# The second attention's joined weights made inside the loop, by ScalarE, and a reordered prologue

**Profiler page.** The page is one execution under the profiler, slowest core; times in us unless marked ns, Lnnn a source line. Parts: engine busy times, 40 slices in busy tenths (PEclk is TensorE's granted clock), DMA queues, the critical chain, the costliest instruction groups (busy, mean ns, idle before and its releaser), DMA issues. The chain is left out here.

```text
span 273.4 us, 3855 instructions; the slowest of 8 cores (267.8 to 273.4 us)
## 1 busy us (share of the span) xinstructions
PE 241.1 (88%) x1189; PEld 187.3 (69%) x1189; DVE 198.9 (73%) x501; ACT 119.1 (44%) x332; POOL 97.6 (36%) x168
## 2 busy tenths in 40 slices
PE   6799969998968989979899889699949989799894
PEld 5796866676848847659477567388818767568673
DVE  5138863386987959899879899874975699974550
ACT  0046221345525458555564584417333644262511
POOL 9100620102623144345434365570774246230200
PEclk9669999999996899999979999858985999999999
DMA  4999600101010010010100000000000000000000
GB/s 52 309 283 322 192 1 2 40 0 40 4 40 0 1 39 4 0 40 2 24 18 0 22 0 0 19 0 4 0 0 0 4 0 4 19 0 20 2 19 19
DMA packets 10676, 10.56 MB, mean 39 GB/s; under 512 B 1824, under 2 KB 10016, under 8 KB 10656
## 3 DMA queue, kind: packets, MB, share of 16 engines
q1 hardware_dynamic: 10368, 10.27, 13.0%
q10 hardware_dynamic: 288, 0.05, 0.1%
HBM read 9.79 MB, written 0.52 MB: 38 GB/s over the span
## 5 line engine op out<-in xcount | busy, mean ns | idle before, releaser
L1135 PE MATMUL ps<-vo,pT 128*128 128x256 f32 (+1 forms) x200 | 47.5, 385 | 1.0 <-ACT pT L558 1.0
L1135 PEld LDWEIGHTS ps<-vo,pT 128*128 128x128 f32 (+1 forms) x200 | 37.3, 194 | 8.4 <-issue 4.0
L930 DVE SCALAR_TENSOR_TENSOR xbc<-raw,cols,xbc 128x128 f32<-128x128 f32 x96 | 38.7, 418 | 1.1 <-ACT xbc L661 1.1
L1118 PE MATMUL ps<-qk,xT 128*128 128x462 f32 (+1 forms) x96 | 37.1, 508 | 0.6 <-DVE qk L979 0.6
L1156 PEld LDWEIGHTS ps<-hnT,w_in 128*128 128x128 f32 x180 | 25.8, 222 | 6.9 <-ACT hnT L652 5.3
L436 POOL TENSOR_SCALAR st<-st 128x1 f32<-128x1 f32 x24 | 5.6, 233 | 66.0 <-ACT junk L595 31.0
L1156 PE MATMUL ps<-hnT,w_in 128*128 128x128 f32 x180 | 27.6, 311 | 1.7 <-ACT hnT L652 1.4
L1118 PEld LDWEIGHTS ps<-qk,xT 128*128 128x128 f32 x96 | 17.9, 191 | 13.3 <-issue 11.0
L552 ACT ACTIVATE sc<-sc 128x462 f32<-128x462 f32 (+1 forms) x32 | 16.4, 526 | 23.8 <-DVE sc L755 23.4
L508 POOL TENSOR_TENSOR bc_part<-raw,cols 128x128 f32<-128x128 f32 (+1 forms) x24 | 12.3, 514 | 25.3 <-ACT xbc L661 24.0
L755 DVE TENSOR_TENSOR sc<-ps,mx 128x462 f32<-128x462 f32 (+1 forms) x32 | 17.9, 559 | 2.3
(11 more groups left out here) (174 smaller groups left out, 484.7 us busy)
## 6 DMA issues: line engine op xcount, KB each, us to landing
w_in<-in_in_proj SPq DMA_DIRECT2D x1, 1288.0 KB, 19.0
wk<-in_Wk SPq DMA_DIRECT2D x4, 256.0 KB, 7.8
wqT<-in_WqT SPq DMA_DIRECT2D x2, 512.0 KB, 9.6
xT<-in_xT SPq DMA_DIRECT2D x8, 128.0 KB, 2.2
wv<-in_Wv SPq DMA_DIRECT2D x1, 1024.0 KB, 10.8
wo<-in_Wo SPq DMA_DIRECT2D x1, 1024.0 KB, 15.0
xb<-in_x SPq DMA_DIRECT2D x8, 128.0 KB, 2.2
w_out<-in_out_proj SPq DMA_DIRECT2D x1, 512.0 KB, 13.5
```

The costliest lines, as they stand in the source:

```text
L930: i = dve.scalar_tensor_tensor(x, raw[:, j, k - 1:k - 1 + P], cw[:, j, k - 1:k], x, ALU.mult, ALU.add)
L1118: pe.matmul(ps[g][:, 0:w], xT[:, k, :], qk0[:, k, h0 * SK:h0 * SK + w], start=(k == 0), stop=False)
L1135: m = pe.matmul(acc, pT[0:rows, k, :], vo[0:rows, k * D:(k + 1) * D], start=(k == 0), stop=(k == len(kts) - 1))
```

**Starting point.**

| | before |
|---|---|
| time, median of 3 runs | 273.75 us (272.9 to 284.98) |
| profiled execution's own time | 275.09 us |
| its span, slowest core (all cores) | 273.4 us (267.8 to 273.4) |
| TensorE (PE) busy | 241.1 us, 88% |
| VectorE (DVE) busy | 198.9 us, 73% |
| ScalarE (ACT) busy | 119.1 us, 44% |
| GpSimd (POOL) busy | 97.6 us, 36% |

**Computes.**

```python
x = _L0_xattn_ref(x, ctx, ctx, mask, Wq, bq, Wk, bk, Wv, bv, Wo, bo, gamma, beta)   # 16 heads, layer norm
h = _mamba2_block(x, ...)             # in_proj, conv, scan, gate, out_proj
def _cross_attention(x, enc, pad_mask, ln_w, ln_b, Wq, Wk, Wv, Wo):
    xn = _ln(x, ln_w, ln_b)
    q = (xn @ Wq).reshape(b, Lq, N_HEADS, dh)
    k = (enc @ Wk).reshape(b, Lk, N_HEADS, dh)
    v = (enc @ Wv).reshape(b, Lk, N_HEADS, dh)
    scores = jnp.einsum('bqhd,bkhd->bhqk', q, k) * np.float32(1.0 / np.sqrt(dh))
    scores = jnp.where(pad_mask[:, None, None, :], jnp.float32(-1000000000.0), scores)
    p = jax.nn.softmax(scores, axis=-1)
    ctx = jnp.einsum('bhqk,bkhd->bqhd', p, v).reshape(b, Lq, D)
    return x + ctx @ Wo
```

**Modification.** The four query joins (`QK1_FILL` and on) and the three value joins (`VO1_FILL` and on) are taken out of the prologue. TensorE does two query joins each in iterations 2 and 3 and one value join each in iterations 4, 5 and 6, in banks 6 and 7; all seven are moved by ScalarE. `project_bc`, which writes bank 7, waits for the moves. In the prologue `in_proj` is loaded behind the four small weights instead of ahead of them, VectorE makes the operands `vz0` and `kz1` ahead of the sums and the normalizing of tile 0, and the warm-up has 10 products instead of 6.

```diff
-WARM_UP = 6
+WARM_UP = 10
 BY_DVE = set(range(KT_FILL, QK_FILL)) | {VT_FILL, VT_FILL + 1, KT1_FILL} | {
-    n for first, last in ((QK_FILL, VT_FILL), (VO_FILL, FILLS)) for n in range(first, last) if n % 2}
+    n for first, last in ((QK_FILL, VT_FILL), (VO_FILL, FILLS)) for n in range(first, last) if n % 2 and n < QK1_FILL}
+LATE = {2: [(QK1_FILL, 7), (QK1_FILL + 1, 6)], 3: [(QK1_FILL + 2, 7), (QK1_FILL + 3, 6)],
+        4: [(VO1_FILL, 7)], 5: [(VO1_FILL + 1, 7)], 6: [(VO1_FILL + 2, 7)]}
+def late_until(i):
+    return sum(len(LATE[k]) for k in LATE if k < i)
...
             sp.dma_start(wo[:, :, :], rows("Wo")).then_inc(ld_wo, 16)
-            sp.dma_start(w_in[:, :, :], rows("in_proj")).then_inc(ld_win, 16)
             for w, name in enumerate(("Wv1", "Wo1", "Wk1", "Wq1T")):
                 sp.dma_start(wl1[:, w], rows(name)).then_inc(ld_l1, 16)
+            sp.dma_start(w_in[:, :, :], rows("in_proj")).then_inc(ld_win, 16)
... ScalarE
+            def late_move(at, i):
+                for k, (n, bank) in enumerate(LATE.get(i, ())):
+                    if k == at:
+                        act.wait_ge(late_mm, late_until(i) + k + 1)
+                        for dst, src in fill_views(n):
+                            e = act.copy(dst, src)
+                        e.then_inc(late_moved, 1)
-            steps = [(conv_silu, 3), (h_square, 2), (s0_exps_first, 0), (hn_move, 2), (s0_exps_rest, 0),
+            steps = [(conv_silu, 3), (late_move_first, 0), (h_square, 2), (s0_exps_first, 0), (hn_move, 2), (late_move_second, 0), (s0_exps_rest, 0),
-            moves(range(QK1_FILL, VO1_FILL))
-            moves(range(VO1_FILL, FILLS))
... VectorE
-            run_steps(FIRST, steps, whole_only, {next_state})
+            s0_shift_first(0)
+            s0_shift_rest(0)
             dve.wait_ge(zeroed, 3)
             for n, (j0, j1) in enumerate(J_SPLIT, VT_FILL):
...
             e.then_inc(pro_dve, 1)
+            s0_sums(0)
+            s0_norm(0)
             moves(range(VO_FILL, QK1_FILL))
             s0_shift_first(1)
-            moves(range(QK1_FILL, VO1_FILL))
-            moves(range(VO1_FILL, FILLS))
             s0_shift_rest(1)
... TensorE
+            def late_fill(at, i):
+                for k, (n, to) in enumerate(LATE.get(i, ())):
+                    if k == at:
+                        pe.wait_ge(raw_moved[1], i - 2)
+                        pe.wait_ge(raw_moved[0], i - 2)
+                        pe.wait_ge(late_moved, late_until(i - 1))
+                        if n < VO1_FILL:
+                            j, c = divmod(n - QK1_FILL, KD)
+                            pe.matmul(fill_bank(n)[:, 0:4 * SK], wl1[:, 3, j, c * P:(c + 1) * P], kz1[:, j, :],
+                                      start=True, stop=True).then_inc(late_mm, 1)
+                        else:
+                            join_values(VO1_FILL, KT1, vz1, wl1[:, 1], VZ1_STEP, [2 * (n - VO1_FILL)], late_mm)
             def project_bc(t):
+                pe.wait_ge(late_moved, late_until(t + 3))
-            steps = [(turn_xn, 5), (mix, 4), (scores0, 0), (turn_probs0, 1), (turn_hn, 2), (add_state, 4),
+            steps = [(turn_xn, 5), (mix, 4), (late_fill_first, 0), (scores0, 0), (turn_probs0, 1), (late_fill_second, 0), (turn_hn, 2), (add_state, 4),
             run_steps(SECOND, steps[:early], whole_only, carried_only)
             moved(KT1_FILL)
-            for j in range(KD):
-                for k in range(KD):
-                    n = QK1_FILL + j * KD + k
-                    pe.matmul(bank(n)[:, 0:4 * SK], wl1[:, 3, j, k * P:(k + 1) * P], kz1[:, j, :],
-                              start=True, stop=True).then_inc(pro_mm, 1)
             moved(VT1_FILL)
-            join_values(VO1_FILL, KT1, vz1, wl1[:, 1], VZ1_STEP)
-            for n in (FILLS - 2, FILLS - 1):
+            for n in (QK1_FILL - 2, QK1_FILL - 1):
                 moved(n)
```

More of the change, by code:

```diff
@@ L312, in build @@
         x2_eps, y0_eps, h_eps = sem("x2_eps"), sem("y0_eps"), sem("h_eps")
-        zeroed = sem("zeroed")
+        zeroed, late_mm, late_moved = sem("zeroed"), sem("late_mm"), sem("late_moved")
         mix_ready = [sem("mix_ready0"), sem("mix_ready1")]
+        late_bank = {n: ps[b] for fills in LATE.values() for n, b in fills}
         def fill_bank(n):
-            return ps[FILL_BANKS[n % len(FILL_BANKS)]]
+            return late_bank[n] if n in late_bank else ps[FILL_BANKS[n % len(FILL_BANKS)]]
         def turned(dst, kts, n, pair):
@@ L687, in u_move, with late_move_first, late_move_second @@
                     act.activation(uT[:, k, :], u_ps[:, k * P:(k + 1) * P], ACT.Copy, scale=gw[:, k:k + 1]).then_inc(uT_ready, 1)
+            def late_move(at, i):
[5 more added lines that the diff above has]
+                        e.then_inc(late_moved, 1)
+            def late_move_first(i):
+                late_move(0, i)
+            def late_move_second(i):
+                late_move(1, i)
             def moves(fills):
@@ L1072, in bank @@
             def bank(n):
-                if n >= len(FILL_BANKS):
+                if len(FILL_BANKS) <= n < QK1_FILL:
                     moved(n - len(FILL_BANKS))
@@ L1093, in join_queries, with join_values @@
                 m.then_inc(pro_mm, 1)
-            def join_values(first, kts, values, w, step):
+            def join_values(first, kts, values, w, step, pairs=None, done=pro_mm):
                 width = step - P
-                for pair in range(0, len(kts), 2):
+                for pair in pairs or range(0, len(kts), 2):
                     dst = bank(first + pair // 2)
@@ L1106, in join_values, with late_fill_first, late_fill_second @@
                                           start=(j == blocks[0]), stop=(j == blocks[-1]))
-                    m.then_inc(pro_mm, 1)
+                    m.then_inc(done, 1)
+            def late_fill(at, i):
[10 more added lines that the diff above has]
+                            join_values(VO1_FILL, KT1, vz1, wl1[:, 1], VZ1_STEP, [2 * (n - VO1_FILL)], late_mm)
+            def late_fill_first(i):
+                late_fill(0, i)
+            def late_fill_second(i):
+                late_fill(1, i)
             def scores0(t):
```

**Estimate beforehand.** The prediction took TensorE, busy for 88% of the span, to bound the kernel, with VectorE close behind outside the prologue. Sum: 273.75 - 7.1 - 2.5 + 1.1 + 1.0 + 0.2 = 266.5 us, between 262 and 271.5.

**After the run.** Faster: a run takes 3.6% less time than it did.

The changed kernel takes 264.15 us (median; 263.62 to 264.78) where the kernel before takes 273.79: a ratio of 0.9644, 95% interval 0.9598 to 0.969, so 9.6 us faster by the medians. The profiled execution's slowest core spans 262.5 us against 273.4.

A forecast was written before the change was run, and what follows sets the result against it.

The forecast's parts named there:

- The joins leave the prologue: Prologue: four query joins and the second attention's value joins, 2.24 and 2.75 us of TensorE in a row, leave the path.
- They cost 2.1 us in the loop: Loop: iteration 2's two joins add 1.1 us, ScalarE's copies about 1 us; joins of iterations 3 to 6 vanish waiting for hn.
- these terms of the forecast: Joins' move: 2.24 and 2.75 us leave the prologue; 1.1 us for iteration 2 and 1.0 us for copies come back.
- TensorE packed denser might be granted less clock: Later in the kernel: one more low-clock stretch costs 5 us, giving about 276 us; slower by over 2% had chance 0.03.
- The wait for vz, 2.1 us, is all on the path since the loads have landed: Prologue, first join of values: TensorE's 2.11 us wait for VectorE's vz should go with the new order of operands.
- The order of loads gives nothing: Prologue: no term in the sum for the loads' order; the loads were taken to have landed by then.
- The longer warm-up gives 2.5 us: Prologue start: 20 warm-up instructions instead of 12 close a 2.94 us gap; an earlier clock rise was counted as 2.5 us.
- The prologue's two terms: Prologue: the removed wait for vz, 2.11 us, and the longer warm-up's earlier clock, 2.5 us.
- the delay of the longer warm-up: Prologue start: the 20 warm-up instructions take about 7.8 us and delay the work by 0.2 us.

**Why the time fell within the range, and which steps were off.**

The changed kernel took 264.15 us, 9.6 less than before. The main cause is the place of the seven joins: with the rest of the change kept and only the joins and their copies put back into the prologue the kernel took 270.99 us, a ratio to before of 0.9854 instead of 0.9644, 5.7 us (give or take 2). The other 4.0 us are the prologue's (the same ratio, 0.9854), and there the landing of the small weights, the four of the second attention, is the step on which the rest hangs. Below, hn is the normalized tile that VectorE hands to TensorE once in each iteration, and vz the operand that it makes for the first join of values.

- **The joins leave the prologue, 5.0 us on the path.** Right. The stretch from tile 1's scores to tile 2's fell from 16.0 to 11.2 us on every core, with one join of iteration 2 already in it.
- **They cost 2.1 us in the loop: 1.1 for the first two, 1.0 for ScalarE's copies, nothing for the others.** The first part came: with all seven joins made once more in the loop, beside those in the prologue, TensorE started on hn of iteration 2 at 22.6 us behind the start of tile 1's scores instead of 21.6. The copies were mis-sized; no row had priced them. The next stretch, from hn to hn, grew by 0.3 us (16.8 against 16.5 or 16.6 on most cores) where ScalarE made them, and by nothing where the joins were only repeated. That the later joins would vanish in the wait for hn was right: from iteration 4 to 6 hn came every 17.5 and 17.6 us with and without joins, since VectorE, 15.7 us at work in each and 1.1 us waiting for GpSimd, sets the pace, and in iteration 5 TensorE's wait for hn fell from 1.68 to 0.38 us. What was missing is a gain: the stretches from iteration 3 to 4 and from 6 to 7 shrank by 0.7 and 0.5 us in the mean of the cores, by the clock. So behind tile 1's scores the joins' move won 5.0 us (217.2 us to the end against 222.2) where these terms of the forecast give 2.9. And with 5 us of repeated joins added, of which nothing was used, the same way took 221.8 us against 222.2.
- **TensorE packed denser might be granted less clock.** The opposite. The mean granted clock of the cores rose from between 0.925 and 0.949 to between 0.948 and 0.987. In iteration 6 the wait of 1.8 us for hn was followed by the lower level on 14 of the 24 cores without joins in the loop (three kernels; from tile 6's scores to tile 7's 20.7 or 20.8 us, the rest 19.3 or 19.4); with joins in the loop that wait was 1.3 us, and it was followed by the lower level on none of 36 cores (four kernels, and four cores of a fifth; 18.9 on all). In iteration 3 it fell on all of the 24, and with joins the stretch stayed at 18.4 to 18.7 us on 14 of these 36. Why on these and not on the others isn't settled.
- **The wait for vz, 2.1 us, is all on the path since the loads have landed.** This step failed. It held for cores 0 and 3 (2.11 and 2.21 us), and core 0 was the only one that was read. On the other six TensorE waited for the small weights; on core 1 it stood 6.11 us for them, and in the 12 us around and behind the wait's end the granted clock was 0.66. With the order of operands alone undone the changed kernel lost 1.0 us (0.9682 against 0.9644), with overlapping intervals.
- **The order of loads gives nothing.** Left out of the sum, and wrong. With in_proj ahead of the small weights again, and nothing else undone, the changed kernel lost 5.1 us (0.983 against 0.9644), and tile 1's scores began at 45.5 us, as in the kernel before, although warm-up and operands were the new ones.
- **The longer warm-up gives 2.5 us.** Its mechanism was right, and its size, taken alone, was not seen. The first projection took 7.08 us on the slowest core of before and 3.69 on that of the changed kernel, and this is what the Trainium skill says in "TensorE: Matmul & The Clock Gate", "What's actually happening": TensorE's default is the throttled state and activity releases it. But most cores of before had the early clock already, 18.9 to 20.4 us at tile 0's scores against 22.1 to 24.4 on three, and those ran into the wait for the small weights. With the warm-up alone undone the ratio moved by 0.0008, 0.2 us; its interval of about 2.4 us either way does not quite exclude the 2.5.

The parts of the prologue lean on each other. The loads' order alone on the kernel before gave 1.0 us (0.9964, interval 0.9928 to 1.0001), since a core whose clock rises late is then held by its own slow start, and since on six of eight cores vz now made TensorE wait. All three gave 4.0 us. Which of warm-up and operands supplies more of the 3 us between these isn't told apart; neither was tried alone on the kernel before.

The forecast of 266.5 us thus stood close in part by luck. The prologue's two terms, less the delay of the longer warm-up, give 4.4 us where 4.0 were measured, but by another way: the loads' order, which was missed, carries what was counted for vz and the warm-up. The rest of the distance is the loop, where the copies cost less than counted and the clock gave time back.

**What to carry to other kernels.**

Read the prologue on all cores before pricing it: the slowest core of one execution waited for VectorE, others for a DMA, and a change pays only when it shortens all the chains that take turns in being last. Put one-time work of the busiest engine ahead of a recurring wait inside the loop, even if the operands are there earlier: where another engine sets the pace it is taken in for nothing, and where no wait stands, as in iteration 2 here, it costs its length. Choose milestones that the change does not move itself. Order loads by the moment at which the bottleneck needs them: 1.3 MB that GpSimd scaled at 30 us and TensorE first read at 67 us stood in front of 1 MB that it waited for at 34 us.

**What the runs showed of the hardware.**

A short wait can cost more than its length. In the kernel before, TensorE stood 6.11 us for the small weights on core 1, and the 16 instructions behind the wait took 3.69 us; without a wait the same 16 took 1.95. The Trainium skill describes this in "TensorE: Matmul & The Clock Gate", "HAM oscillation — how this bites in real kernels": a wait for DMA throttles the clock again, and the work behind it starts cold. The trace agrees. Unexpected was how short a wait was followed by the lower level in the middle of dense work: 1.77 us for hn in iteration 6, after which two instructions took 1.92 us instead of 1.10, on 14 of 24 cores; 1.33 us at the same place was followed by it on none of 36. The length alone does not decide: a wait of 1.30 us for the small weights was followed by 3.69 us for the 16 instructions (changed kernel with a warm-up of 6, core 1), and one of 1.66 us by 2.01 us (changed kernel with the joins in the prologue, core 0). And useless products can be free: 5 us of them, most of them placed ahead of such waits, left the way from tile 1's scores to the end at 221.8 us against 222.2.
